# A graph network on one core: twelve of 25 spans of the unweighted sum by edge list, and three smaller moves

## The edit

It has four parts. In the unweighted sum, spans 0 to 11 no longer go by cells: their part of the edge list is loaded, GpSimd fetches the source row of each edge from a copy of the normed rows in memory (36 tiles of 128 rows per span), ScalarE and VectorE split each tile into a high and a low half, VectorE makes a 128 x 256 one-hot of the destinations, and TensorE adds four products per tile. Each of these spans runs in one step together with one of the spans 12 to 23, which keep the old way; span 24 stands alone. The normed rows are stored block by block in hop two. In hop two the load of the next block's x is issued behind all four groups of lists and not behind the third. The span limits are found from the first and last entry of each partition's piece of the sorted list, with one product and one comparison, in place of 24 comparisons over the whole list. The operations on edge keys move from behind the first layer norm to between its chunks 5 to 12.

```diff
+LISTED = 12
+STEPS = NJ - LISTED
+HALVED = 3
 # SP
             def hop2_block(k, q):
                 for g in range(GROUPS):
                     load_dst(1, k, q, g)
-                    if g == 2:
-                        load_x(*next_block(k, q))
+                load_x(*next_block(k, q))
                 if is_block(*last_block(k, q)):
                     store_x1(*last_block(k, q))
+                if is_block(*last_block(*last_block(k, q))):
+                    store_nr(*last_block(*last_block(k, q)))
+            def list_step(k, q):
...
+                    sp.wait_ge(fetched_mm, FETCHES_BEFORE + listed_before(k, q) - BT)
...
+                sp.dma_start(by_list[q], edges[bass.ds(first, SLAB), :].rearrange("(p t) c -> p t c", p=P)).then_inc(list_in[q], 16)
 # GpSimd
+            def fetch_listed(k, q):
...
+                for t in range(BT):
+                    n = HALVES_BEFORE + listed_before(k, q) + t
+                    if not (is_first(k, q) and t < RING):
+                        pool.wait_ge(lo_made, n - RING + 1)
+                    pool.sem_inc(opened, 1)
+                    pool.indirect_dma_start(list_rows[t % RING], None, far_table[2],
+                                            bass.IndirectOffsetOnAxis(by_list[q][:, t, 0:1], 0)).then_inc(rows_in[t % RING], 16)
 # ScalarE
+            def listed_hi(k, q, t):
+                n = listed_before(k, q) + t
+                act.wait_ge(rows_in[t % RING], listed_count(k, q, t))
+                if not (is_first(k, q) and t < HALVED):
+                    act.wait_ge(fetched_mm, FETCHES_BEFORE + n - HALVED + 1)
+                act.copy(list_halves[t % HALVED][:, 0:D], list_rows[t % RING]).then_inc(hi_made, 1)
+            def gin_step(k, q):
                 for i in range(NT):
                     keep_count(k, q, i)
...
+                    for t in listed_at(i):
+                        if t + 1 < BT and not is_past(k, q, LISTED):
+                            listed_hi(k, q, t + 1)
+                        elif t + 1 == BT and not is_past(*following(k, q), LISTED):
+                            listed_hi(*following(k, q), 0)
 # VectorE
-            for J in range(NJ - 1):
-                last = dve.scalar_tensor_tensor(out=flat_below[J], in0=flat_f, scalar=float((J + 1) * SPAN),
-                                                in1=ones[:, 0:1].to_broadcast([P, FLAT]), op0=ALU.is_lt, op1=ALU.mult,
-                                                accum_out=below[:, J:J + 1])
+            dve.tensor_scalar(flat_low, flat_f, -BIG, None, ALU.add).then_inc(prep, 1)
+            dve.tensor_scalar(above_last, limits, flat_f[:, FLAT - 1:FLAT], None, ALU.is_gt).then_inc(prep, 1)
+            dve.tensor_scalar(above_first, limits, flat_f[:, 0:1], None, ALU.is_gt).then_inc(prep, 1)
...
+            chain(dve.scalar_tensor_tensor(out=flat_less, in0=ps[0:LIMITS, 6:8, :].rearrange("p b n -> p (b n)")[:, 0:FLAT],
+                                           scalar=limit_col, in1=ones[0:LIMITS, 0:1].to_broadcast([LIMITS, FLAT]),
+                                           op0=ALU.is_lt, op1=ALU.mult, accum_out=part))
...
+            def make_keys(c):
+                if c == 5:
+                    dve.wait_ge(listed_in, 16 * NJ)
...
             for c in range(CHUNKS + 2):
...
                 if c < CHUNKS:
                     ln_scales(c)
+                make_keys(c)
                 if c > 1:
                     support_lo(c - 2)
...
+            def listed_put(k, q, t):
...
+                dve.tensor_scalar(list_put[t % HALVED], iota[:, :], list_dst[q][:, t:t + 1], None, ALU.is_equal).then_inc(put_w_made, 1)
+            def listed_lo(k, q, t):
+                n = listed_before(k, q) + t
+                halves_ = list_halves[t % HALVED]
+                dve.wait_ge(hi_made, HALVES_BEFORE + n + 1)
+                dve.tensor_tensor(halves_[:, D:TWO], list_rows[t % RING], halves_[:, 0:D].bitcast(F32), ALU.subtract).then_inc(lo_made, 1)
+            def gin_step(k, q):
...
                 for i in range(NT):
-                    hots(k, q, i)
+                    hots(k, q, i + 3)
+                    for t in listed_at(i):
+                        to = (k, q, t + 1) if t + 1 < BT else (*following(k, q), 0)
+                        if not is_past(*to[0:2], LISTED):
+                            listed_put(*to)
+                            listed_lo(*to)
 # TensorE
+            def apply_listed(k, q, t):
+                n = listed_before(k, q) + t
+                pe.wait_ge(lo_made, HALVES_BEFORE + n + 1)
+                pe.wait_ge(put_w_made, FETCHES_BEFORE + n + 1)
...
+                for a in range(DH):
+                    for x in range(2):
+                        mm = pe.matmul(bank(SUMS + 2 + a, SPAN), list_halves[t % HALVED][:, x * D + a * P:x * D + (a + 1) * P],
+                                       list_put[t % HALVED], start=(t == 0 and x == 0), stop=(t == BT - 1 and x == 1))
+                mm.then_inc(fetched_mm, 1)
+            def gin_step(k, q):
...
                 for i in range(NT):
                     build(k, q, i + 2)
+                    if not is_past(k, q, LISTED):
+                        for t in listed_at(i):
+                            apply_listed(k, q, t)
...
                     apply(k, q, i)
```

More of the change, by code:

```diff
@@ L71 @@
 assert NT % QUAD == 1 and NJ == 2 * (NT // 4) + 1 and NT % GRING == 0
+assert STEPS % 2 == 1 and STEPS == LISTED + 1 and BT % RING == 0 and BT % HALVED == 0
 assert NP == GROUP_AT[-1] and QUAD * NP % RING == 0 and QUAD * NQ % RING == 0 and GROUPS % 2 == 0
@@ L102, in over_quads, with over_steps @@
     step(NT // QUAD, 0)
+def over_steps(eng, step):
+    for q in range(2):
+        step(0, q)
+    with eng.Fori(1, STEPS // 2 - 1) as k:
+        for q in range(2):
+            step(k, q)
+    for n in range(STEPS - 3, STEPS):
+        step(n // 2, n % 2)
 def next_block(k, q):
@@ L225, in gnn @@
         flat_f = edge_buf[:, EDGES:EDGES + FLAT]
-        flat_below = [big[:, J * FLAT:(J + 1) * FLAT] for J in range(NJ - 1)]
-        assert (NJ - 1) * FLAT <= H_AT
+        LIMITS = NJ - 1
+        flat_low = big[:, 0:FLAT]
+        flat_less = big[0:LIMITS, FLAT:2 * FLAT]
+        limits, above_first, above_last, at_limit = [big[:, 2 * FLAT + k * LIMITS:2 * FLAT + (k + 1) * LIMITS] for k in range(4)]
+        limit_col = big[0:LIMITS, 2 * FLAT + 4 * LIMITS:2 * FLAT + 4 * LIMITS + 1]
+        whole, part, start_col = [big[0:LIMITS, 2 * FLAT + 4 * LIMITS + k:2 * FLAT + 4 * LIMITS + k + 1] for k in (1, 2, 3)]
+        assert 2 * FLAT + 4 * LIMITS + 4 <= H_AT and 512 < FLAT <= 1024
         listed = work[:, 0:3 * EDGES].bitcast(I32).rearrange("p (n c) -> p n c", c=3)
@@ L298, in gnn @@
         count = [words(work_r, SPAN) for _ in range(GRING)]
+        by_list = [words(work, 3 * BT).bitcast(I32).rearrange("p (t c) -> p t c", c=3) for _ in range(2)]
+        list_dst = [words(work, BT) for _ in range(2)]
+        list_rows = [words(work, D) for _ in range(RING)]
+        list_halves = [words(work_r, TWO) for _ in range(HALVED)]
+        list_put = [words(work_r, SPAN) for _ in range(HALVED)]
         own_rows = words(work, TWO).rearrange("p (b d) -> p b d", d=D)
         own = words(work, TWO).rearrange("p (b d) -> p b d", d=D)
+        assert at[0] <= 8 * CW
         at = [0]
@@ L461, in gnn @@
         own_added = sem("own_added")
+        list_in = [sem(f"list_in{k}") for k in range(2)]
+        list_numbered = sem("list_numbered")
+        nr_stored = sem("nr_stored")
         span_kept = sem("span_kept")
@@ L567, in bc_count, with listed_before, listed_count, listed_at @@
             return 16 * (GROUPS // 2) * QUAD * k + 16 * ((h * NT + q) * (GROUPS // 2) + g // 2 + 1)
+        HALVES_BEFORE, FETCHES_BEFORE = 2 * NP * NT, 2 * NQ * NT
+        def listed_before(k, q):
+            return 2 * BT * k + BT * q
+        def listed_count(k, q, t):
+            s = t % RING
+            before_ = 2 * len(range(s, NT * NQ, RING))
+            return 32 * (BT // RING) * k + 16 * (before_ + (BT // RING) * q + t // RING + 1)
+        def listed_at(i):
+            return range(-(-i * BT // NT), -(-(i + 1) * BT // NT))
         def column(of, J, k, q):
@@ L675, in _ @@
             sp.dma_start(w1_sb, W1.rearrange("(k p) m -> p k m", p=P)).then_inc(weights_in, 16)
+            with sp.If(near):
+                over_steps(sp, list_step)
+            with sp.Else():
+                sp.wait_ge(nr_made, NT)
             sp.wait_ge(summed, 1)
@@ L717, in x1_back @@
             def x1_back(i, q, tiles):
-                sp.dma_start(x1_in[:, q, 0:tiles, :], rows_of(x1_dram, 2 * i + q, tiles)).then_inc(x1_loaded[q], 16)
+                sp.dma_start(x1_in[:, q, 0:tiles, :], rows_of(x1_dram, 2 * i + q, tiles)).then_inc(xr_in[q], 16)
             def result_out(i, q, tiles):
@@ L754, in _ @@
                       allow_small_or_imprecise_dtypes=True).then_inc(consts_made, 1)
```

(132 more changed lines are left out.)

106 lines of the change are left out of this document (45 added, 61 removed).

## What the kernel has to compute

```python
h = relu(layernorm(x))
support = h @ weight
h1 = segment_sum(edge_weight[:, None] * support[dst], src)   # hop one
h2 = segment_sum(edge_weight[:, None] * h1[dst], src)        # hop two
x1 = x + relu(hop_w[0] * h1 + hop_w[1] * h2 + h)
h = relu(layernorm(x1))
agg = segment_sum(h[src], dst)                               # the unweighted sum
h = (1 + eps) * h + agg
for n in (1, 2, 3):
    h = elu(batchnorm(h @ W[n] + b[n]))     # 256 -> 512 -> 1024 -> 512
out = x1 + h @ W4 + b4
```

## The kernel as it stood

| | before |
|---|---|
| time, median of 3 runs | 3742.14 us (3741.8 to 3742.84) |
| the profiled execution: own time, span | 3744.8 us, 3743.3 us |
| TensorE busy (matmul; weight load) | 3058.0 us (82%); 2659.9 us (71%) |
| VectorE busy | 2914.1 us (78%) |
| ScalarE busy | 1569.9 us (42%) |
| GpSimd busy | 1108.6 us (30%) |
| mean granted TensorE clock | 0.952 |

### Its profile

The page is one execution under the profiler, slowest core; times in us unless marked ns, Lnnn a source line. Parts: engine busy times, 40 slices in busy tenths (PEclk is TensorE's granted clock), DMA queues, the critical chain, the costliest instruction groups (busy, mean ns, idle before and its releaser), DMA issues.

```text
span 3743.3 us, 80589 instructions
## 1 busy us (share of the span) xinstructions
PE 3058.0 (82%) x19363; PEld 2659.9 (71%) x19363; DVE 2914.1 (78%) x8515; ACT 1569.9 (42%) x3434; POOL 1108.6 (30%) x1101
## 2 busy tenths in 40 slices
PE   4565638888888787777777699999999769989989
PEld 3334427787777676666666599999999658878877
DVE  5899988898888888888888877777777455558766
ACT  3100003333333443333333465656666335447656
POOL 1103326666666555555555400000000010000000
PEclk9798869999999899999999899999999879989999
DMA  4100005555555455444444400000000002233214
GB/s 125 36 1 1 2 22 149 141 148 142 151 142 141 122 142 139 132 138 133 136 135 131 111 2 2 1 2 1 2 1 1 23 9 105 95 128 106 95 53 126
DMA packets 187055, 306.06 MB, mean 82 GB/s; under 512 B 31343, under 2 KB 153460, under 8 KB 186740
## 3 DMA queue, kind: packets, MB, share of 16 engines
q1 hardware_dynamic: 139700, 174.57, 15.4%
q0 software_dynamic: 47040, 128.51, 12.6%
HBM read 251.44 MB, written 51.54 MB: 81 GB/s over the span
## 4 chain that ended last, share of the span: by engine, by line
PE 41%; DVE 10%; issue 6%; DMA 5%; DVEq 2%; ACT 1%; SPq 1%; POOL 0%; ACTq 0%; POOLq 0%
PE ps L2045 15%; PE ps L2018 6%; PE ps L2019 6%; PE ps L2020 6%; DMA work<-dst_rows 4%; PE ps L2033 4%; DVE work_r L1481 2%; DVE work L1473 2%; PE ps L2159 2%; PE ps L1969 1%; DVE work_r L1462 1%; DVE work_r L1451 1%; DVE big_r L1593 1%; PE ps L1990 1%; DMA work<-far_table,work 1%
## 5 line engine op out<-in xcount | busy, mean ns | idle before, releaser
L819 POOL DMA_INDIRECT work<-far_table,work x980 | 969.9, 990 | 650.3 <-PE ps L1990 375.7
L1969 PE MATMUL ps<-big_r,work_r 128*128 128x256 f32 x4116 | 849.6, 328 | 200.2 <-DVE work_r L1451 200.2
L946 ACT ACTIVATE work_r<-ps,edge_buf 128x256 fp32r<-128x256 f32 x1078 | 509.7, 473 | 903.0 <-PE ps L1969 887.2
L1969 PEld LDWEIGHTS ps<-big_r,work_r 128*128 128x128 f32 x4116 | 633.2, 192 | 288.9 <-DVE work_r L1451 124.3
L2045 PE MATMUL ps<-work_r,big_r 128*128 128x256 f32 x4900 | 740.5, 303 | 6.4 <-ACT work_r L1028 6.4
L1990 PE MATMUL ps<-work 128*128 128x256 f32 x1960 | 602.3, 389 | 103.7 <-DMA work<-far_table,work 96.6
L2045 PEld LDWEIGHTS ps<-work_r,big_r 128*128 128x128 f32 x4900 | 676.0, 193 | 8.4 <-issue 8.2
L1028 ACT CAST work_r<-ps 128x256 fp32r<-128x256 f32 x1225 | 454.4, 373 | 306.9 <-PE ps L2033 303.2
L1481 DVE SCALAR_TENSOR_TENSOR work_r<-ps,edge_buf,work_r 128x256 fp32r<-128x256 f32 x1078 | 515.2, 478 | 6.7 <-ACT work_r L946 1.8
L1634 DVE TENSOR_SCALAR work_h<-iota,edge_buf 128x128 bf16<-128x128 bf16 x1225 | 312.0, 255 | 194.6 <-PE ps L2033 154.5
L1990 PEld LDWEIGHTS ps<-work 128*128 128x128 f32 x1960 | 301.0, 190 | 132.7 <-DVE work L1473 59.9
(11 more groups left out here) (218 smaller groups left out, 4152.0 us busy)
## 6 DMA issues: line engine op xcount, KB each, us to landing
work<-dst_rows SPq DMA_DIRECT2D x294, 192.0 KB
z_dram<-sum_b SPq DMA_DIRECT2D x24, 964.0 KB, 4.1
sum_b<-z_dram SPq DMA_DIRECT2D x24, 964.0 KB, 5.2
work<-far_table,work POOLq DMA_INDIRECT x980
work<-dst_rows SPq DMA_DIRECT2D x98, 128.0 KB
far_table<-sum_b SPq DMA_DIRECT2D x50, 128.0 KB, 2.6
w<-x SPq DMA_DIRECT2D x49, 128.0 KB
x_dram<-w_hi SPq DMA_DIRECT2D x49, 128.0 KB, 3.4
```

What stands on the lines that cost most here:

```text
L819: pool.indirect_dma_start(fetched[s], None, far_table[h], bass.IndirectOffsetOnAxis(row_i[q % 2][:, m:m + 1], 0)).then_inc(rows_in[s], 16)
L946: act.activation(msgs[s][:, 0:D], bank(s, D), ACT.Copy, scale=column(w_tab, BY_PE[p], k, q)).then_inc(hi_made, 1)
L1969: mm = pe.matmul(bank(s, D), pick[g % 2][b][:, j * P:(j + 1) * P], halves_r[:, 2 * J + b, x, :], start=(b, x) == of[0], stop=(b, x) == of[-1])
```

## On the chip

Run time went down by 5.1%.

The changed kernel takes 3550.96 us, median of 3 runs (3550.58 to 3552.02), against 3742.14 us: a ratio of 0.9489, with a 95% interval of 0.9468 to 0.9511. It is 191.2 us faster.

The account below looks back on a forecast made before the run. TensorE paces the unweighted sum; in a paired step TensorE, VectorE and GpSimd are nearly balanced, 51 us with waits. Gains of 110 + 40 + 15 + 19 = 184 us give 3558 us, between 3495 and 3645.

Parts of the forecast that it names:

- That TensorE's count of matmuls sets what a listed span saves: Unweighted sum: TensorE sets the pace at 0.121 us a matmul; twelve paired steps of 51 us, a gain of about 110.
- my unweighted sum of before: Unweighted sum before the change: 25 spans of 249 matmuls each, about 30.1 us apiece, 753 us in all.
- the 2 us that I had added to 49 for waits: Paired step of the unweighted sum: three engines nearly balanced, VectorE at 49 us, so with waits 51 us was taken.
- That the load of the next block's x, ahead of the last lists, costs hop two a wait in every block: Hop two: VectorE's wait for the last group of lists, 71 us over 49 blocks, ends; 40 us counted as gain.
- the discount for the stores: Hop two: of 71 us of ended waits only 40 counted, because each block also stores another tile.
- That the limits would take 8 us and not 23: Start: limits from 5.83 to 28.51 us become one product and a few short operations, 8 us; a gain of 15.
- That the keys fit into the gaps of the norm's chunks: Start: keys, 129.53 to 153.94 us, move into gaps of 3.39 us per chunk; 24 us, of which 19 counted.
- The way to the other side: Unweighted sum: late fetches stall ScalarE's counts and TensorE; 64 us a step, sum 798 us, kernel 3757 us; slower 0.05.

## Review

### Why the prediction was right, and which terms were off

The kernel became 191 us faster; I had forecast 184 us, 3558 us against the measured 3551. **The main cause is the listed spans: they take 104 us from the unweighted sum, 769.2 to 665.1 us, and with all spans put back on cells alone the stage lasted 768.6 us.** Fewer matmuls do it: 36 tiles of four for one span instead of 49 cells of five, 5109 in the stage instead of 6321. That the sum came so close is in part luck: hop two gave 21 us more than I had counted and the start 4 more, while the unweighted sum gave 6 less, and hop one and the dense layers, which I had left as they were, took 8 and 2 us more.

- **That TensorE's count of matmuls sets what a listed span saves**: right in its size, 110 us forecast and 104 measured. A paired step, one listed span together with one span by cells, lasted 52.7 us where I took 51. But the count was not the whole mechanism, and all three prices were off. I had TensorE at 48 us a step, VectorE at 49 and GpSimd far below at 35.
  - TensorE: with nearly all fetches left out a step took 50.5 us, and 93% of its chain of waits was matmuls. I had counted 249 matmuls for a span by cells and 397 for a paired step; the traces have 253 and 405 (24 x 253 + 249 = 6321 before, 12 x 405 + 249 = 5109 after). At my 0.121 us each this is 49 us. The four that I missed in each span also made my unweighted sum of before 753 us in place of 769.2; most of that error fell out of the difference.
  - VectorE is busy for 43.1 us of a step (327.11 of 400 us, times 52.7): I had added up durations that overlap.
  - GpSimd: I had priced 36 fetches at their duration, 0.967 us. But from the start of one to the start of the next it takes 1.32 us (median), because at least 0.30 us lie between them: 47.5 us a step and not 35. What GpSimd waits beyond that for a free buffer of the ring of four is about 6 us a step (47 of 400 us); a buffer comes free when VectorE has made the low half of the tile four places earlier, and the five longest fetches on the chain took 3.9 to 4.9 us from the start of their issue to landing. How much of the step this ring costs, and how much GpSimd's own pace, was not tried: no run has a deeper ring.

  With half of the listed products taken out the step fell by 1.9 us only, with the fetches taken out by 2.1 us, with both by 9.2 us. So TensorE and the way of the fetches were two nearly equal limits, and the 2 us that I had added to 49 for waits stand where these two meet.

The Trainium skill, "Perfetto Trace Analysis", section "Identifying the Most-Contended Engine", says that matmul busy share does not tell how close TensorE is to its limit, and points to the share of peak FLOPs and to the weight loads instead. The trace bears out the first half: a matmul share of 94% stood beside a chain that was only half matmuls, and when the fetches were taken away and the chain was 93% matmuls, the share was 97%. The weight loads went from 88% (350.45 of 400 us) to 92% (366.04), so in this stage they tell little more.

The Trainium skill, "DMA: Bandwidth & Descriptors", section "Anatomy of one DMA — SWDGE (gpsimd) path", gives about 2.0 us plus the bytes over 436 thousand per us for a transfer from GpSimd's queue; for 128 rows of 1 KB this is an estimate of 2.3 us. The five longest fetches on the chain of waits took 3.9 to 4.9 us, of which about 1.0 us is GpSimd's issuing; for these late ones the measurement decides.

- **That the load of the next block's x, ahead of the last lists, costs hop two a wait in every block**: right in its mechanism; the term was mis-sized. VectorE waited 50.8 us over 35 blocks for the last group of lists, which I extended to 71 us over 49 (the trace has 67.2 over all 49), and I counted 40, because each block also stores another tile. Hop two fell by 61.1 us, and with the old order alone put back it lasted 865.5 us, against 864.6 before. The full wait came back as time, less the stores: with the new order and without the stores hop two lasted 793.6 us, 71.0 less than before, and with them 803.5. So the mis-sized step was the discount for the stores: I took off 31 us, and they cost 9.9.

- **That the limits would take 8 us and not 23**: right. They took 6.1 us, and the first norm began 15.9 us earlier, at 12.60 and not 28.51 us; I had counted 15.

- **That the keys fit into the gaps of the norm's chunks**: right. They gave 20.2 us, I had counted 19. The gaps of 3.39 us a chunk took most of them in, and 3.43 us came back as a wait for the stores of the first product, which the trace of before does not have behind the keys. This and the limits are read from the timelines; neither was put back alone.

- **The way to the other side**, late fetches that stall ScalarE's counts up to 64 us a step, did not come about: a step lasted 52.7 us. ScalarE does wait for rows, 87.5 us of 400 or 11.5 us a step, but with nearly all fetches left out a step still took 50.5 us, so most of that wait costs nothing here.

- **What I did not see**: hop one, whose code is the same, was 8.1 us longer (745.4 against 737.3). The cause stays open.

### What to carry to other kernels

When a stage moves work from one engine to others until several are nearly level, price each by busy time and not by summed durations, and price an engine that issues transfers by the distance from one issue to the next: 1.32 us here, where the issue itself lasts 0.98. Where the buffers form a ring, also work out its round trip (the slot, the transfer and every step until the slot is free, divided by the number of slots); no run here tried another ring. Taking away one limit of two nearly equal ones shows little, here 22 and 26 us; both at once gave 111. A transfer that is not urgent goes behind one that the busiest engine waits for in every round: here putting one load behind another gave 62 us of its stage.

### What the runs showed of the hardware that I had not expected

GpSimd's fetches keep a distance. Between 2200 and 2600 us of the changed kernel there are 267 of them, with 0.98 us as the median duration; no gap between two is under 0.30 us, and 211 of the 266 gaps are 0.30 to 0.35 us, whether the trace names a wait for VectorE or none:

```profile
2304.36 1.13 POOL L933 DMA_INDIRECT work<-far_table,work  x1 [0.31 <-issue]
2305.79 1.03 POOL L933 DMA_INDIRECT work<-far_table,work  x1 [0.30 <-issue]
2307.12 1.01 POOL L933 DMA_INDIRECT work<-far_table,work  x1 [0.30 <-DVE work_r L1801]
```

What fills the 0.30 us was not tried.

Short operations of VectorE overlap by a quarter. From 2200 to 2600 us of the changed kernel, the durations of its groups add up to 428.4 us, its busy time is 327.1 us. The timeline shows how: each operation starts before the last one ends.

```profile
2302.46 0.41 DVE L1801 TENSOR_TENSOR work_r<-work,work_r 128x256 fp32r<-128x256 f32 x1
2302.80 0.24 DVE L1767 TENSOR_SCALAR work_h<-iota,edge_buf 128x128 bf16<-128x128 bf16 x1
2302.96 0.27 DVE L1768 TENSOR_SCALAR work_h<-iota,edge_buf 128x256 bf16<-128x256 bf16 x1
```

Hop one, with the same instructions, lasted 737.3 us before the change and 735.2 us with the listed spans undone, but 737.8 to 749.7 us in six profiled executions of kernels with the listed spans: the changed kernel twice, and the four that were made from it. In the changed kernel the granted clock of that stage was 0.98 and 0.97, with the spans undone and in the kernel before 0.99. But the clock is not the whole of it: at 0.99 the stage also lasted 740.6 us (half of the listed products left out) and 742.4 us (the fetches left out too). What else makes it longer was not tried.
